# Each product of zeros cut into two of 256 columns, in a two-layer decoder on eight cores

**Profiler page.** How to read it: one execution, slowest core, us unless ns; L and a number is a source line. 1 busy time by engine, 2 the same in 40 slices (tenths; PEclk the granted TensorE clock), 3 DMA queues, 4 the chain that set the end, 5 groups by cost and what they waited for, 6 DMA issues and landing times.

```text
span 113.1 us, 3322 instructions; the slowest of 8 cores (109.9 to 113.1 us)
## 1 busy us (share of the span) xinstructions
PE 101.9 (90%) x1319; PEld 70.4 (62%) x1319; DVE 83.4 (74%) x234; ACT 44.9 (40%) x118; POOL 34.8 (31%) x58
## 2 busy tenths in 40 slices
PE   5988998999999999999884999998999999989960
PEld 2554674556599999867454756663687645573450
DVE  6639998798757586887871588968946766995871
ACT  2322614253256863278140152551440447474200
POOL 5000596540223534121100450000003308989021
PEclk9999999999999999999997699999999999999998
DMA  3648471763545315634343369985600000000001
GB/s 86 136 101 130 93 177 67 178 192 104 182 146 170 93 44 139 125 64 135 107 88 96 62 159 339 262 210 88 149 0 6 0 0 0 0 6 0 0 0 46
DMA packets 8414, 11.25 MB, mean 99 GB/s; under 512 B 2120, under 2 KB 4432, under 8 KB 8400
## 3 DMA queue, kind: packets, MB, share of 16 engines
q1 hardware_dynamic: 7680, 10.75, 37.1%
q10 hardware_dynamic: 720, 0.30, 1.1%
HBM read 10.92 MB, written 0.13 MB: 98 GB/s over the span
## 4 chain that ended last, share of the span: by engine, by line
PE 61%; DVE 12%; POOL 11%; issue 6%; ACT 6%; POOLq 1%; ACTq 0%; DVEq 0%
PE s_psum L781 8%; POOL f_addw L1774 5%; POOL s_addw L1774 5%; PE s_psum L963 4%; PE f_psum L963 4%; PE s_psum L1053 3%; PE f_psum L1053 3%; PE f_psum L1066 3%; PE s_psum L1066 3%; PE s_psum L942 3%; PE s_psum L974 2%; DVE s_mx L1484 2%; PE f_psum L974 2%; PE f_psum L942 2%; PE f_psum L1008 2%
## 5 line engine op out<-in xcount | busy, mean ns | idle before, releaser
L1784 POOL TENSOR_TENSOR s_rstd<-s_ve,con 128x1 f32<-128x1 f32 x6 | 3.4, 566 | 39.8 <-DVE s_ve L1541 39.8
L781 PE MATMUL s_psum<-blank 128*128 128x512 bf16 x37 | 12.3, 436 | 1.2 <-DVE blank L1688 1.2
L1262 ACT ACTIVATE f_PT<-f_psum 128x512 f32<-128x512 f32 x8 | 4.7, 597 | 7.9 <-PE f_psum L963 7.9
L781 PE MATMUL f_psum<-blank 128*128 128x512 bf16 x19 | 6.7, 393 | 0.0
L1262 ACT ACTIVATE s_PT<-s_psum 128x512 f32<-128x512 f32 x8 | 4.6, 594 | 4.6 <-PE s_psum L963 4.6
L781 PEld LDWEIGHTS s_psum<-blank 128*128 128x128 bf16 x37 | 4.0, 114 | 3.8 <-issue 1.6
L1484 DVE TENSOR_REDUCE s_mx<-s_psum 128x16 f32<-128x1024 f32 x4 | 4.9, 1222 | 1.5 <-PE s_psum L947 1.2
L1730 POOL TENSOR_TENSOR s_xb<-s_x,row 128x128 f32<-128x128 f32 x4 | 1.8, 456 | 11.2 <-DMA row<-in_rows 10.1
L963 PE MATMUL s_psum<-con,s_P 128*128 128x128 f32 x32 | 4.8, 283 | 0.5 <-DVE s_P L1489 0.4
L963 PE MATMUL f_psum<-con,f_P 128*128 128x128 f32 x32 | 5.0, 285 | 0.2
L1053 PE MATMUL f_psum<-f_xT,w_sb 128*128 128x128 f32 x32 | 4.9, 281 | 0.0
(11 more groups left out here) (379 smaller groups left out, 277.6 us busy)
## 6 DMA issues: line engine op xcount, KB each, us to landing
w_sb<-in_moe_w SPq DMA_DIRECT2D x8, 256.0 KB, 4.0
tw_sb<-in_ff_tw SPq DMA_DIRECT2D x16, 128.0 KB, 3.9
tw_sb<-in_ff_tw SPq DMA_DIRECT2D x4, 512.0 KB, 5.4
tw_plain<-in_ff_tw SPq DMA_DIRECT2D x4, 256.0 KB, 4.2
sq<-in_squares SPq DMA_DIRECT2D x3, 256.0 KB, 2.7
base<-in_ff_w SPq DMA_DIRECT2D x8, 64.0 KB, 2.4
row<-in_rows SPq DMA_DIRECT2D x1, 388.0 KB, 4.2
sq<-in_squares SPq DMA_DIRECT2D x3, 128.0 KB, 4.8
```

What stands on the lines that cost most here:

```text
L781: mm(bank, blank[:, 0:128], blank[:, :], start=True, stop=True)
L1262: fn(u.PT[:, b, :, :, :].rearrange("p a c q -> p (a c q)"), s.bank[bank][:, :], ACT.Exp, scale=SCALE).then_inc(s.sem["free_" + bank], 1)
L1784: tt(u.rstd[:, :], u.ve[:, :], C("neghalf"), ALU.pow).then_inc(s.sem["rstd"], 1)
```

**Timings so far.**

- time, median of 3 (lowest to highest): 115.36 us (115.25 to 115.46)
- profiled execution: its time / span of its slowest core: 115.18 us / 113.1 us
- TensorE busy; matmul records and weight-load records: 101.9 us (90%); 1319 and 1319
- VectorE, ScalarE, GpSimd busy: 83.4, 44.9, 34.8 us
- products of zeros (L781): number, their entry in the chain for bank s_psum: 37 + 19; 8%
- instruction queue q8: packets, MB: 10, 0.16
- core 4, 57.12 us: L990 for s, 64 products: 0.86 us, in one piece
- core 4, granted clock, 55 to 60 / 60 to 65 / 65 to 70 us: 1.00 / 0.66 / 1.00
- cores 1 and 3: L990 for f, 64 products: in one piece (core 3: 0.86 us)
- cores 0, 4, 5, 7: wait inside L990 for f, put down to "issue": 1.3, 1.8, 1.0, 1.3 us

**Reference program.**

```python
x = _layernorm(x + _L0_attn_ref(x, ...))                 # causal attention, 16 heads of 8
x = _layernorm(x + _L0_xattn_ref(x, ctx_1024, ..., mask)) # attention to the context, masked
x = _layernorm(x + _L0_ffn_ref(x, Wg, W1, W2))           # 8 experts, the best 2 of each token
x = _layernorm(x + _L1_attn_ref(x, ...))                 # rotary; scores * exp(-g*diff), no softmax
x = _layernorm(x + _L1_xattn_ref(x, ctx_1024, ctx_1024, ...)) # causal, then to the context
x = _layernorm(x + _L1_ffn_ref(x, ...))                  # weights mixed per batch by a gate, gelu
```

**Change tried.** keep_busy writes two products for each one of before: the columns 0 to 255 of the bank, then 256 to 511. Both take the same 128x128 weights of zeros, which are loaded ahead of each. The columns streamed are the same in number; each filler has two matmul records and two weight-load records in place of one and one.

```diff
             def keep_busy(bank, times):
 
                 for _ in range(times):
-                    mm(bank, blank[:, 0:128], blank[:, :], start=True, stop=True)
+                    for half in range(2):
+                        mm(bank[:, 256 * half:256 * half + 256], blank[:, 0:128], blank[:, 256 * half:256 * half + 256], start=True, stop=True)
```

**Forecast.** TensorE was taken as the bound, busy 90% of the span. Cutting fillers 0.0 us, about 0.7 us less wait and part of 1.3 us put the slowest core near 112.0; with 2.1 us beside it, 114.3 us, range 113.0 to 115.8.

**Effect.** The edit saved 2.5% of the run time.

The changed kernel takes 112.33 us (112.31 to 112.79, 4 runs); the kernel before takes 115.38 us (115.25 to 115.46, 4 runs). The ratio is 0.975, with a 95% interval of 0.972 to 0.977: faster by about 3.05 us.

A forecast was written before the change was run, and what follows sets the result against it.

The forecast's parts named there:

- A filler in halves costs what a whole one does: TensorE's 56 products of zeros: a column costs the same in either form, so cutting them adds 0.0 us.
- The hole of 0.7 to 1.8 us inside the 64 products of L990: TensorE, stream f: read as waiting for its next instruction packet; 1.8 us after 24 products on the slowest core.
- About 0.7 us of the 1.8 us wait goes: Slowest core's L990 wait: packet boundary 64 records earlier, its block lasting 5.4 us in place of 4.7, saves about 0.7 us.
- A shorter hole should save part of the remaining 1.3 us: Core 4 after its hole, 60 to 65 us at clock 0.66: a shorter hole also saves part of 1.3 us.
- The rival, boundaries that meet another dense stretch: Moved boundaries meet a dense or DMA-laden stretch, all eight cores stall, clock drops: 116.2 us; slower given 0.25.

**Why the prediction had the direction right and the size wrong.**

The main cause: on six of eight cores TensorE ran out of instructions in the middle of its densest stretch, and the change made the next packet of instructions come in time. On the core that set the time before, the hole was 1.82 us, and 1.10 us more followed from it, an estimated 0.9 of them by the half clock behind it; these 2.92 us are gone, and the time fell by 3.05 us. 16 records that do nothing but wait, put at the head of the old program, gave 112.88 us with every filler whole; cutting only the 24 fillers behind the hole gave a ratio of 1.005 (1.000 to 1.010). In the old kernel already, the two cores without a hole ended at 109.9 and 110.4 us, as the eight cores do now (109.6 to 110.4).

- **A filler in halves costs what a whole one does: right.** Four halves took 0.60 us where two whole ones took 0.59.
- **The hole of 0.7 to 1.8 us inside the 64 products of L990 is a late packet of TensorE's own instructions, and the position in the program matters: right.** The core whose packet on the instruction queue started at 57.32 us had 1.82 us of hole, the one that had it at 54.27 us had none. With four records added ahead, the hole moved from behind product 24 to behind product 22. The Trainium skill, "Runtime: NRT & Kernel Launch", section Instruction fetch mechanics, has a refill in blocks of 256 instructions. The trace agrees: one core of the old kernel ran dry at two places, on its first packet and on its fifth, 1,024 records apart. The same section calls the cost of a crossing mostly hidden; here one crossing wasn't, with 0.7 to 1.8 us.
- **"About 0.7 us of the 1.8 us wait goes": wrong, and this is the term that was mis-sized.** The prediction took the packet to be ready at a fixed time after its block begins, and compared the lengths of two blocks. It had both lengths too short, 4.7 and 5.4 us: counted back 256 records along the timeline of the core that set the time, the block that ends at the hole began at about 53.7 us and lasted 5.2 us, and the one of the changed kernel began at about 50.7 us and lasted 6.5, which alone would give 1.2 to 1.3 us in place of 0.7. Above all, the packet's start is not at a fixed time behind the block's: on that core it was 3.6 us in the old kernel and 0.6 in the changed one. On six of eight cores of the old program it started 0.95 us or more behind the end of a wait for the keys of stream f (f_K), which comes on every core 2.38 us after TensorE starts the scores of stream s (L942). From there to the record that ran dry TensorE needs only 2.9 us, and from the packet's start until TensorE goes on it was 2.2 to 2.7 us with the transfers of weights held back and 2.7 to 3.5 us with them under way. With the quickest packet of the old kernel's six that is 0.95 + 2.66 - 2.89 = 0.72 us of hole, as measured on that core. With the changed program the packet starts before that wait, and even before those scores: 4.9 to 5.8 us earlier on those six cores, while the place that needs it comes only about 1 us earlier. So the whole hole went, on all cores, with some 2 us to spare.
- **"A shorter hole should save part of the remaining 1.3 us" for the clock: too small.** No hole is left to idle in, so the clock stays at 1.00 there, and all that followed from the hole on that core (1.10 us) came back. The sum also has a slip: a slowest core near 112.0 us and 2.1 us beside it make 114.1 us, not 114.3; either is far from 112.33.
- **The rival, boundaries that meet another dense stretch, with 116.2 us: did not happen.** Beyond the 0.4 to 0.5 us at one place that both kernels have, no wait for issue appears on any core after the change.
- **Traffic, the transfers of weights by DMA**, which I later took for the cause of the late start, is not it. With them held back and no byte moved on the core for 5 us and more, seven of eight cores still started the packet late and had holes of 0.4 to 0.7 us. With the transfers under way a packet took up to 3.5 us in place of 2.7, and the hole was up to 1.8 us.

What stays open is which record sends the request, and why two cores of the old kernel sent it ahead of the wait for f_K and six behind it: the program is the same on all of them, and with four records more five cores were early and three late. That this wait holds the request back is read from where the packets start, 0.9 us or more behind its end on the late cores, and at its end or ahead of it on the early ones; it was not tried to free f_K sooner in place of moving records.

**What to carry to other kernels.**

Where a trace shows a gap put down to "issue" inside a run of equal products, look at the instruction queue: if the cores that have the gap are those whose packet starts late, it is the program that is missing, not data. Here it was cured by moving records, not by speeding any up; a dense run of small products close behind a wait is the place to look at, if a packet's records end within that run. By the same token any edit that adds or removes records shifts this, so a change of 1 to 3 us with no reason in the work it touched should first be checked for a hole that came or went (a few records that only wait, at a place where TensorE has work queued, are a cheap probe).

**What the hardware showed beyond that.**

- Bare waits are expensive for TensorE's sequencer: 64 records of two waits each, behind the head fillers, which are released at 1.18 us, put the first real product at 8.20 us, some 0.11 us for each record; 16 of them hid behind the 3.17 us of fillers.
- The granted clock behind a hole of TensorE at this place: it stayed at 1.00 behind 1.28 us idle (cores 0 and 7 of the old kernel), and fell to 0.50 for some 3 us behind 1.82 us (core 4) and behind 2.10 us (core 1, with four records of waits). With only the late fillers cut, one core fell to 0.50 behind 1.54 us and another kept 1.00 behind the same 1.54 us.
- The 64 products of L990 with their weight loads, 128 records, pass in 0.86 us where nothing interrupts them, about 7 ns a record. At that pace the 256 records of a 16 KB packet would last an estimated 1.7 us, while TensorE went on 2.2 to 3.5 us after such a packet's start.
